# Another order of turns for the steps of an eight-stage network on one core

### Which function is being tuned?

```python
x = L0_attn_x                                  # (8, 256, 128) as the kernel lays it out
x = _layernorm(x + _L0_attn_ref(x, ...))       # stage 0: state-space scan over 256 steps, 16 states, and an MLP
x = _layernorm(x + _L0_ffn_ref(x, ...))        # stage 1: causal attention and 7 routed experts with a shared one
x = _layernorm(x + _L1_attn_ref(x, ...))       # stage 2: linear attention, 4 heads, cumulative over time
x = _layernorm(x + _L1_ffn_ref(x, ...))        # stage 3: MLP with binarised weights
x = _layernorm(x + _L2_attn_ref(x, ...))       # stage 4: attention, 16 heads
x = _layernorm(x + _L2_ffn_ref(x, ...))        # stage 5: 8 routed experts
x = _layernorm(x + _L3_attn_ref(x, ...))       # stage 6: attention, 16 heads, with a running penalty and a kept set of keys
x = _layernorm(x + _L3_ffn_ref(x, ...))        # stage 7: 8 routed experts with a shared one

# the recurrence of stage 0, for each time step t
h = dA_t * h + dBu_t
y_t = einsum('bdn,bn->bd', h, c_t)
```

### What does the change do?

Only the table `TURNS` differs. It came from another search over orders, whose model of the time holds a rule for TensorE's half clock that was fitted to six traces. The same steps with the same parts are there; many turn numbers of stages 0 to 4 move by a few places, some `0.hc` products go to the other engine, and for the parts of chunk 2 of stage 4 from about turn 2340 on, and in all of stages 5, 6 and 7 that were compared, the numbers are the same in both tables. No code, buffer or transfer size is touched.

```diff
-        215, 228, 231, 246, 250, 259, 264), ("0.hc", 0, 0): (163, -190, -194, -205, -221, -217, 213, 235, 244, 255, 240, -258,
...
-        PREP): (16, 20), ("0.b", 0, PREP): (23, 34), ("4.l", 0, PREP): (75, 141, 296, 197), ("4.k", 0, PREP): (111,), ("4.a", 0,
-        PREP): (203, 211, 160, 170, 333, 370, 226, 239), ("4.g", 0, PREP): (222, 234, 173, 175, 373, 388, 298, 302), ("4.st", 0,
...
+        230, 245, 248, 262, 267), ("0.hc", 0, 0): (-187, -143, -203, -183, -198, -244, -213, 238, -221, -255, 234, 241, -265,
...
+        0, 2): (49, 60, 69, 71, 80, 86, 96, 108, 110, 114, 129, 134, 144, 149, 156, 163), ("0.hc", 0, 2): (-52, -64, -88, -84,
...
+        ("4.l", 0, PREP): (70, 135, 295, 199), ("4.k", 0, PREP): (90,), ("4.a", 0, PREP): (208, 215, 160, 173, 331, 347, 239,
+        251), ("4.g", 0, PREP): (222, 233, 177, 182, 374, 384, 296, 300), ("4.st", 0, PREP): (281, 184, 386, 308), ("1.n", 1, 0):
```

More of the change, by code:

```diff
@@ L377 @@
 TURNS = {
[34 rows of a table removed]
-        (1378, 1389), ("0.e", 0, 3): (1390, 1395, 1401, 1404), ("0.w", 0, PREP): (6,), ("0.a", 0, PREP): (7, 9, 10), ("0.f", 0,
-        PREP): (16, 20), ("0.b", 0, PREP): (23, 34), ("4.l", 0, PREP): (75, 141, 296, 197), ("4.k", 0, PREP): (111,), ("4.a", 0,
-        PREP): (203, 211, 160, 170, 333, 370, 226, 239), ("4.g", 0, PREP): (222, 234, 173, 175, 373, 388, 298, 302), ("4.st", 0,
-        PREP): (281, 179, 393, 308), ("1.n", 1, 0): (383, 387), ("1.kq", 1, 0): (395, 406, 411, 410, 416, 425), ("1.r", 1, 0):
[50 rows of a table removed]
-        1875), ("1.a", 1, PREP): (60, 71, 74), ("2.t", 2, 0): (996, 1002, 1007, 1004, 1009, 1019, 1054, 1061, 1065, 1062, 1066,
[22 rows of a table removed]
-        (2063, 2068, 2073, 2079, -2081), ("3.p", 3, PREP): (392, 417, 435, 440, 445, 453, 495, 511), ("3.b", 3, PREP): (394, 396),
[46 rows of a table removed]
-        (2572, 2575), ("f", 4, 3): (2577, 2579, 2581, 2583, -2585), ("load", 4, PREP): (1242,), ("4.b", 4, PREP): (1299, 1326),
-        ("4.c", 4, PREP): (1305,), ("5.r", 5, 0): (1975, 1979, 1983, 1992), ("5.wt", 5, 0): (1998, 2007), ("ew", 5, 0): (2009,),
[15 rows of a table removed]
-        ("load", 5, PREP): (1880,), ("6.qk", 6, 0): (2621, 2628, 2660, 2668, 2673, 2676, 2826, 2832, 2835, 2902, 2916, 2938, 3008,
[53 rows of a table removed]
-        3665, 3669, 3672), ("load", 6, PREP): (2587,), ("6.a", 6, PREP): (2614,), ("6.b2", 6, PREP): (2737, 2752), ("7.up", 7, 0):
[22 rows of a table removed]
-        7, PREP): (2920,)}
[34 rows of a table added]
+        1400, 1404), ("0.w", 0, PREP): (6,), ("0.a", 0, PREP): (7, 9, 10), ("0.f", 0, PREP): (16, 20), ("0.b", 0, PREP): (22, 33),
+        ("4.l", 0, PREP): (70, 135, 295, 199), ("4.k", 0, PREP): (90,), ("4.a", 0, PREP): (208, 215, 160, 173, 331, 347, 239,
+        251), ("4.g", 0, PREP): (222, 233, 177, 182, 374, 384, 296, 300), ("4.st", 0, PREP): (281, 184, 386, 308), ("1.n", 1, 0):
[50 rows of a table added]
+        1817, 1825, 1834, 1839, 1847), ("1.e", 1, 3): (1854,), ("f", 1, 3): (1856, 1859, 1865, 1871, 1875), ("1.a", 1, PREP): (63,
[22 rows of a table added]
+        ("3.x", 3, 3): (2036,), ("3.o", 3, 3): (2053, 2061), ("f", 3, 3): (2062, 2066, 2071, 2078, -2080), ("3.b", 3, PREP): (392,
+        397), ("3.p", 3, PREP): (393, 426, 435, 445, 457, 480, 499, 507), ("4.qk", 4, 0): (1309, 1321, 1295, 1303, 1307, 1317,
[46 rows of a table added]
+        2583, -2585), ("load", 4, PREP): (1242,), ("4.c", 4, PREP): (1294,), ("4.b", 4, PREP): (1305, 1322), ("5.r", 5, 0): (1976,
[15 rows of a table added]
+        ("5.e", 5, 3): (2901,), ("f", 5, 3): (2904, 2907, 2910, 2914, 2917), ("load", 5, PREP): (1880,), ("6.qk", 6, 0): (2621,
[53 rows of a table added]
+        3617, 3648, 3654), ("6.e", 6, 3): (3657,), ("f", 6, 3): (3659, 3662, 3665, 3669, 3672), ("load", 6, PREP): (2587,),
+        ("6.a", 6, PREP): (2614,), ("6.b2", 6, PREP): (2737, 2752), ("7.up", 7, 0): (3696, 3710, 3713, 3711, 3722, 3727, 3732,
[21 rows of a table added]
+        ("7.e", 7, 3): (3947,), ("g", 7, 3): (3948, 3949, 3950), ("load", 7, PREP): (2920,)}
```

### What does the profiler show before the change?

One profiled execution on the slowest core, in us unless ns is written; L12 is line 12 of the kernel. 1 busy time (PEld: TensorE's weight loads), 2 busy tenths in 40 slices (PEclk: granted clock), 3 DMA queues, 4 the chain that ended last, 5 costly groups with the idle time before them and its releaser, 6 DMA issues.

```text
span 1321.6 us, 25941 instructions
## 1 busy us (share of the span) xinstructions
PE 1271.3 (96%) x8634; PEld 894.4 (68%) x8634; DVE 934.1 (71%) x3620; ACT 898.9 (68%) x2502; POOL 772.9 (58%) x850
## 2 busy tenths in 40 slices
PE   8899789999998999999999999999999999999997
PEld 4256366668743777778776677777788877776665
DVE  6988988877768788757666454787697678655254
ACT  6857799868575898776877665466788757755231
POOL 1997876668448667565665865356534424433434
PEclk9778789999998999999999999999999999999999
DMA  8761000110052000110200101202100011001430
GB/s 286 198 182 43 9 2 1 58 58 2 1 162 69 1 1 2 47 66 19 65 1 1 65 1 41 91 2 65 53 33 2 1 45 45 2 1 55 122 96 24
DMA packets 26372, 66.74 MB, mean 51 GB/s; under 512 B 2944, under 2 KB 7808, under 8 KB 25472
## 3 DMA queue, kind: packets, MB, share of 16 engines
q1 hardware_dynamic: 26240, 65.10, 16.2%
HBM read 61.74 MB, written 3.34 MB: 49 GB/s over the span
## 4 chain that ended last, share of the span: by engine, by line
PE 80%; DVE 10%; ACT 4%; POOL 3%; issue 2%; DMA 0%; POOLq 0%; DVEq 0%; SPq 0%; ACTq 0%
PE bank L1217 69%; PE bank L1221 11%; DVE arena L2127 2%; ACT arena L1669 2%; DVE arena L1936 1%; DVE stats L1939 1%; ACT L1669 1%; POOL arena L2567 1%; DVE stats L1950 1%; DVE arena L2193 1%; ACT bank L1669 1%; POOL stats L2490 1%; POOL arena L2499 1%; DVE arena L2191 1%; POOL arena L2566 0%
## 5 line engine op out<-in xcount | busy, mean ns | idle before, releaser
L1669 ACT ACTIVATE arena<-arena 128x256 f32<-128x256 f32 (+4 forms) x804 | 355.8, 447 | 32.4 <-DVE arena L2193 16.9
L1669 ACT ACTIVATE arena<-bank 128x512 f32<-128x512 f32 (+3 forms) x352 | 190.6, 570 | 203.1 <-PE bank L1217 134.9
L1217 PE MATMUL bank<-XT,W 128*128 128x512 f32 (+1 forms) x720 | 286.9, 533 | 6.2 <-DVE arena L2127 6.0
L1217 PEld LDWEIGHTS bank<-W,arena 128*128 128x128 f32 x1888 | 231.1, 194 | 43.7 <-issue 32.5
L2514 POOL TENSOR_TENSOR arena<-arena 128x512 f32<-128x512 f32 (+2 forms) x108 | 171.1, 1598 | 139.4 <-DVE arena L1936 54.9
L1217 PE MATMUL bank<-W,arena 128*128 128x128 f32 (+1 forms) x1888 | 240.9, 278 | 5.2 <-DVE arena L2127 3.9
L1217 PE MATMUL bank<-arena 128*32 128x128 f32 (+8 forms) x2864 | 222.8, 337 | 4.1 <-DVE arena L2193 3.6
L2566 POOL TENSOR_TENSOR arena<-arena 128x256 f32<-128x256 f32 x192 | 118.3, 616 | 169.6 <-DVE arena L2199 169.0
L2567 POOL TENSOR_TENSOR arena<-arena 128x512 f32<-128x512 f32 x192 | 200.5, 1044 | 0.0
L1217 PEld LDWEIGHTS bank<-arena 128*32 128x32 f32 (+4 forms) x2864 | 147.5, 152 | 76.9 <-issue 49.5
L1221 PE MATMUL bank<-CF,arena 128*128 128x128 f32 x1312 | 184.4, 280 | 10.0 <-POOL arena L2567 5.3
(11 more groups left out here) (153 smaller groups left out, 1693.2 us busy)
## 6 DMA issues: line engine op xcount, KB each, us to landing
arena<-rws SPq DMA_DIRECT2D x44, 512.0 KB, 5.7
arena<-rep SPq DMA_DIRECT2D x62, 256.0 KB, 5.5
arena<-rws SPq DMA_DIRECT2D x8, 384.0 KB, 11.5
W<-w SPq DMA_DIRECT2D x1, 2692.0 KB, 9.2
W<-w SPq DMA_DIRECT2D x1, 2316.0 KB, 8.6
W<-w SPq DMA_DIRECT2D x1, 2124.0 KB, 8.8
XT<-wkq SPq DMA_DIRECT2D x4, 512.0 KB, 5.3
W<-w SPq DMA_DIRECT2D x1, 2005.0 KB, 15.1
```

The lines of the kernel that those rows point to most:

```text
L1217: return e.matmul(o, lhsT, rhs, start=start, stop=stop, skip_group_check=True)
L1669: return e.activation(o, a, func, **kw)
```

### How fast was the old version?

| | before |
|---|---|
| median of 3 runs | 1319.98 us |
| profiled execution | 1324.48 us, span 1321.6 us |
| mean granted TensorE clock | 0.968 |
| TensorE (PE) busy | 1271.3 us, 96% of the span |
| VectorE (DVE) busy | 934.1 us, 71% |
| ScalarE (ACT) busy | 898.9 us, 68% |
| GpSimd (POOL) busy | 772.9 us, 58% |
| chain that ended last | PE 80%, DVE 10%, ACT 4%, POOL 3% |

### Did it help?

About level: a run takes 0.42% less time than it did.

The new order takes 1316.26 us, the median of 18 runs (1311.86 to 1320.05), against 1320.21 us for the old one in 18 runs beside it: a ratio of 0.9958 with a 95% interval of 0.9944 to 0.9972. (The ratio makes it 5.5 us; the two medians alone are 4.0 us apart and the two means 4.9 us.) The profiled execution took 1316.18 us, its span is 1314.2 us and its mean granted TensorE clock 0.975 (before: 1324.48, 1321.6 and 0.968).

What follows compares the result with a forecast made beforehand. TensorE was taken to bound the kernel, busy for 1271.3 of 1321.6 us. Closing a quarter of 34 us gives 8.5 us, less 4 us given back, about 4.5 us gained: 1315.5 us, range 1303 to 1326 us.

Steps and rivals of the forecast that it cites:

- where it acts: Early, in scans of stage 0 and first attention steps, where TensorE ran dry or at lower clock: some 34 us together.
- idle time as half of the prize: From 132 to 198 and 396 to 430 us, idle time and clock loss hold some 34 us; a quarter closes, 8.5 us.
- half is given back later: Where moved filler is missing later or a reordered wait for VectorE or GpSimd opens, about 4 us of 8.5 is lost.
- the waits for the scan: Most idle time behind the three stretches is waiting for stage 0's scan on VectorE: 17.5 us, ten waits, one 6.0 us.
- little to be had before 66 us: From 33 to 66 us, 4.8 us idle and up to 9.6 us of clock, but little can go in front of chunk 2.
- The way to the slower side: TensorE meets one scan or GpSimd product late, 6.0 us, plus 4 us of clock: about 1325 us; chance of slower 0.28.

### Why was the prediction right, and where its steps were off?

The forecast was 1315.5 us, faster by 4.5 us; measured were 1316.26 us against 1320.21 us, a ratio of 0.9958 (0.9944 to 0.9972), which is 4.0 us by the medians and 5.5 us by the ratio. The place and the direction were forecast for a reason that the runs bear out; that the size came out so near is luck, as its terms were off.

**The main cause is the clock.** With the new order TensorE spends less time at the half clock early on. Its mean granted clock is 0.9763 over 18 runs, against 0.970 for the old order over 49 runs in two later sets. In the two traces TensorE is busy for 9.3 us less with the same 8634 records, and idle for 1.9 us more. The largest step lies between the end of the MLP of chunk 0 (127 us) and the end of the first attention of chunk 2 (some 225 us): the clock went from 0.88 to 0.95 there and the idle time went up by 2.6 us. That is one pair of traces, though: two other kernels, one with the old and one with the new order up to there, both have 0.91, and behind one and the same wait of 3.5 us the new order ran at the full clock in one trace and at the half clock in another. So the clock's part is carried by the means over the runs and by the following test, not by this stretch.

The test by intervention: with 39 spare matmuls put ahead of eleven early steps that TensorE waits for, and the old order left as it was, the mean clock rose from 0.9701 to 0.9797 and the kernel took 1316.13 us against 1322.37 us, ratio 0.9960, the same gain as the change. With the same spare matmuls in the new order the kernel took 1315.74 us, and the two orders were 1.6 us apart in the mean.

The size: the runs of the old order scatter along 0.84 to 0.90 us for each 0.001 of clock, and the spare matmuls bought 0.55 us for each 0.001 with their own cost in it. The 0.0063 between the two orders are worth 3.5 to 5.7 us by this, out of the 6.9 us between the means of the same runs (1315.49 and 1322.43 us). What is left by this reckoning, 1.2 to 3.4 us, isn't the clock's, and its cause isn't shown. It may lie in which banks the steps get or in the other parts that changed their engine, neither of which was tried alone. One trace of each order at the same clock (0.91) in the stretch from 127 to 225 us shows 1.5 us of it: 96.6 us with the new order there, 98.1 us with the old one. Beside the change itself the old order ran 2 us faster in the mean than in the later sets (1320.43 us), with clocks that are not on record, so the clock's share of the 4.9 us between the means there is not measured.

**Right: where it acts.** The prediction put the gain into the early stretches, behind the scan and the first attentions, and none into the later ones. The last 856 us differ by 0.1 us between the two traces. With the new turns up to number 680 (near 225 us) and the old ones behind, the kernel took 1317.59 us against 1322.40 us for the old order beside it (ratio 0.9951); with the old ones up to 680 and the new ones behind, 1320.22 us (0.9974). In the means that is 5.3 and 2.5 us. The first part has most of it, the second the rest; where in the second the 2.5 us lie, no trace shows. The prediction took the turns of stages 5 to 7 as the same. For stages 6 and 7 they are; in stage 5, 11 numbers differ by up to 8, all before turn 2307.

**Off: idle time as half of the prize.** It added idle time (9.0, 3.9 and 6.1 us) and clock (7.9, 4.0 and 3.4 us) to 34 us and let the change close a quarter of the sum. In the same three windows of the new order's trace (132 to 198 us and 396 to 429 us) the clock's terms fell from 15.3 to 8.3 us and the idle time rose from 19.0 to 20.5 us. From 132 to 198 us there are 18 waits instead of 14, the longest 3.5 us instead of 3.9, and in sum they are longer. In this pair one term moved, and it was the clock's; the sum fell by 5.5 us, a sixth and not a quarter. That idle time isn't the prize holds beyond the pair: over the whole span TensorE is idle for 52.2 and 52.0 us in the two traces with the new order up to 225 us, and for 50.3 and 50.0 us in the two with the old one.

**Off: half is given back later.** No stretch of the new order is longer than the old one's by more than 0.2 us, and the lead of 7.5 us that stood at 450.7 us in the pair of traces is the lead at the end (7.4 us). What opened did so in the winning stretch itself: the 2.6 us more of idle time, with a wait of 3.5 us for a step of VectorE in the place of one of 3.9 us for the scan. That the net came out near 4.5 us is luck: a quarter of 34 us, halved, happens to lie near the real sum.

**Off: the waits for the scan.** The prediction said that most of the idle time in its three stretches is a wait for the scan, 17.5 us in ten waits. Eight of the ten, 7.7 us, lie before 90 us; in the three stretches it is 3.9 and 6.0 of 19.0 us. The wait of 6.0 us isn't fixed by the order either: three other kernels with the old order in that stretch and no spare matmul at that step waited 3.3 us. And none of these is a wait for data: the scan's signal gives back the bank that it reads, and spare matmuls that need only the same bank of PSUM, the memory that TensorE writes its products to, waited just as long (3.33 us there, 3.87 us in the other large one).

**Off: little to be had before 66 us.** The prediction wrote off the stretch from 33 to 66 us, as little can be put in front of it. The change itself bears this out: the clock there is 0.71 in both traces, and the steps that take the first 127.0 us of the old trace take 127.2 us in the new one. But with the spare matmuls, three groups of which run at about 30, 35 and 54 us, the clock from 33 to 66 us was 0.76 in the old order and 0.91 in the new one, and the same steps ended at 123.2 and 122.1 us. The five traces without spare matmuls have 0.71 to 0.76 there and 124.9 to 131.0 us, so only the 0.91 and the two lengths stand clear of them. The stretch called a dead end had the largest loss of clock of any 33 us, 9.6 us.

**The way to the slower side was real, in part.** A late scan or product with a low clock behind it was priced at 1325 us. The old turns with only the new choice of engines for the scan's products took 1326.44 us against 1322.40 us (ratio 1.0023, 1.0007 to 1.0040), with 5.5 us less work on VectorE. The steps that take 127.0 and 125.6 us at the start of two traces of the old order take 131.0 us there, at a clock of 0.80. But over all runs the mean clock, 0.9689 against 0.9699, makes only 0.8 us of the 3.4 us between the means, and no single late product was found that makes the rest. So relief of VectorE isn't the cause of the gain.

### What carries over to other kernels?

Where TensorE is nearly always busy, read its busy time beside its granted clock: the same records in less busy time mean a clock, not less work, and idle time can go up while the kernel gets faster. An early stretch at a reduced clock can be worth more as a target than its waits, and a few short matmuls into banks that are free anyway, ahead of steps that wait for data, did there what a search over 3950 turns did. Before a gain is put down to one stretch of two traces, look at the same stretch in other kernels that share its order: here one with the old order took 124.1 us where the first trace had 127.2 us, and the same wait of 3.5 us was followed by the full clock in one trace and by the half clock in another.

### What did the runs show of the hardware?

- One kernel doesn't have one clock. The same program had a mean granted clock of 0.964 to 0.976 over 32 runs, and its time followed (correlation -0.91) over 1316.39 to 1329.08 us. The Trainium skill, "TensorE: Matmul & The Clock Gate", in "Part 1: The HAM clock gate", says that the gate goes by how busy the array has been and that the number of slow matmuls at the start varies between runs of one kernel; the runs here agree in that one program's mean clock spreads as above; how many slow matmuls each had at its start isn't shown.
- The level is one of two: in the traces a matmul group of eight records of 128x128 takes 1.05 to 1.06 us at full clock and 2.08 us right behind a wait of 3.86 or 4.21 us, which is 2.4 and 1.2 GHz. Behind a wait of 3.45 us the same steps ran at the half clock in one trace (3.75 us for four records of 128x512), and behind one of 3.46 us at the full clock in another (1.96 us).
- A reduced clock and a free bank are separate things: the two long waits that the trace puts down to the scan were waits for a PSUM bank, and matmuls on constants into that bank started no earlier (waits of 3.87 and 3.33 us ahead of them).
